# Block sums and their selection in a graph layer: two products on high and low parts, or one in full precision

**Trace summary.** One profiled execution on the slowest core, in us unless ns is written; L12 is line 12 of the kernel. 1 busy time (PEld: TensorE's weight loads), 2 busy tenths in 40 slices (PEclk: granted clock), 3 DMA queues, 4 the chain that ended last, 5 costly groups with the idle time before them and its releaser, 6 DMA issues.

```text
span 1027.0 us, 13772 instructions
## 1 busy us (share of the span) xinstructions
PE 916.8 (89%) x4807; PEld 589.5 (57%) x4807; DVE 440.8 (43%) x903; ACT 192.5 (19%) x327; POOL 745.8 (73%) x789
## 2 busy tenths in 40 slices
PE   3488988989899998989989898988989898898997
PEld 1145755655566565656656465655656565564666
DVE  5343434434444443444444354434434444443543
ACT  2221211211111121112112121211212121121121
POOL 6777777777777777777777777777777777777740
PEclk9589999999989999999999999999999999999999
DMA  8868777877777787777778778777877777777740
GB/s 299 300 194 246 236 232 227 248 235 231 245 231 234 233 248 231 231 238 242 231 231 248 232 230 243 238 229 229 248 235 229 242 238 232 229 244 238 230 142 19
DMA packets 80844, 236.68 MB, mean 230 GB/s; under 512 B 14792, under 2 KB 16590, under 8 KB 80824
## 3 DMA queue, kind: packets, MB, share of 16 engines
q0 software_dynamic: 62560, 205.05, 67.5%
q1 hardware_dynamic: 17844, 31.30, 8.4%
q10 hardware_dynamic: 420, 0.11, 0.1%
HBM read 223.59 MB, written 12.80 MB: 230 GB/s over the span
## 4 chain that ended last, share of the span: by engine, by line
POOL 54%; PE 21%; issue 18%; DMA 4%; DVE 1%; ACT 1%; ACTq 0%; POOLq 0%
POOL raw L359 54%; PE hp L1029 7%; PE y L1046 6%; PE acc L980 4%; DMA raw<-in_x_dram,idx_all 4%; PE acc L992 2%; PE turned L1015 1%; DVE rstT_lo L629 1%; PE turned L1005 1%; ACT rstT_hi L442 1%; PE y L1171 0%; PE hp L1171 0%; DMA idx_first<-in_src_dram 0%; POOL raw L365 0%; DVE rst L623 0%
## 5 line engine op out<-in xcount | busy, mean ns | idle before, releaser
L359 POOL DMA_INDIRECT raw<-in_x_dram,idx_all x780 | 743.0, 953 | 240.1 <-issue 231.5
L980 PE MATMUL acc<-raw,onehot 128*32 128x512 f32 x1564 | 201.5, 627 | 80.1 <-DMA raw<-in_x_dram,idx_all 77.3
L1029 PE MATMUL hp<-w_hi,rstT_hi 128*128 128x512 f32 (+1 forms) x392 | 164.7, 420 | 9.3 <-DVE rstT_lo L629 7.8
L1029 PE MATMUL hp<-w_hi,rstT_lo 128*128 128x512 f32 (+1 forms) x392 | 165.1, 421 | 0.0
L1029 PE MATMUL hp<-w_lo,rstT_hi 128*128 128x512 f32 (+1 forms) x392 | 157.9, 403 | 0.0
L1046 PE MATMUL y<-w_hi,hT_hi 128*128 128x512 f32 x384 | 156.8, 408 | 0.0
L980 PEld LDWEIGHTS acc<-raw,onehot 128*32 128x32 f32 x1564 | 40.3, 111 | 201.0 <-DMA raw<-in_x_dram,idx_all 118.2
L1046 PE MATMUL y<-w_hi,hT_lo 128*128 128x512 f32 x384 | 154.6, 403 | 0.0
L1046 PE MATMUL y<-w_lo,hT_hi 128*128 128x512 f32 x384 | 154.0, 401 | 0.0
L612 DVE TENSOR_TENSOR sums_lo<-acc,sums_hi 128x512 fp32r<-128x512 f32 x66 | 45.7, 692 | 247.1 <-ACT sums_hi L435 247.0
L652 DVE SCALAR_TENSOR_TENSOR hT_lo<-turned,hT_hi 128x512 fp32r<-128x512 f32 (+1 forms) x98 | 67.6, 690 | 147.3 <-ACT hT_hi L449 147.3
(11 more groups left out here) (107 smaller groups left out, 620.7 us busy)
## 6 DMA issues: line engine op xcount, KB each, us to landing
raw<-in_x_dram,idx_all POOLq DMA_INDIRECT x780, 3.8
xt<-in_x_dram SPq DMA_DIRECT2D x48, 256.0 KB
out_dram<-z SPq DMA_DIRECT2D x48, 256.0 KB, 3.8
stage<-in_L_gnn_W_dram SPq DMA_DIRECT2D x6, 512.0 KB, 10.9
hb<-in_L_gnn_W_dram SPq DMA_DIRECT2D x1, 512.0 KB, 5.6
z<-in_L_gnn_W_dram SPq DMA_DIRECT2D x1, 512.0 KB, 6.6
b1b<-in_L_gnn_b_dram SPq DMA_DIRECT2D x1, 512.0 KB, 10.3
stage<-in_dst_dram SPq DMA_DIRECT2D x1, 387.0 KB
```

Source lines behind the costliest of these rows:

```text
L359: pool.indirect_dma_start(out=raw[:, at, b, :], out_offset=None, in_=table[:, :], in_offset=bass.IndirectOffsetOnAxis(ap=idx_all[:, s:s + ...
L980: mm = pe.matmul(acc[b * QN:(b + 1) * QN, :], onehot[:, i, k, :], raw[:, at, b, :], start=(j == 0), stop=(j == max(n for n in range(DEEP) ...
L1029: mm = pe.matmul(hp[h][0:n, :], rstT[b][:, c, 0:n], w1[a][:, c, h * D:(h + 1) * D], start=(c == 0 and a + b == 0), stop=(c == TC - 1 and a ...
```

**Timings so far.**

| what | before |
|---|---|
| median of 3 runs (lowest to highest) | 1027.56 us (1027.02 to 1030.08) |
| the profiled execution: its time, its span | 1029.02 us, 1027.0 us |
| PE busy | 916.8 us (89%) |
| POOL busy | 745.8 us (73%) |
| DVE (VectorE) busy | 440.8 us (43%) |
| ACT busy | 192.5 us (19%) |
| `sums_lo` on DVE, 66 times | 45.7 us, 692 ns each |
| `sums_hi` on ACT, 66 times | 39.4 us, 597 ns each |
| mean granted TensorE clock | 0.97 |

**Task.**

```python
x: (6250, 512)   src, dst: (100000,)   W1: (512, 1024)   W2: (1024, 512)
neigh = segment_sum(x[src], dst, num_segments=6250)
rst = (1.0 + eps[0]) * x + neigh
h = maximum(rst @ W1 + b1, 0.0) @ W2 + b2
out = layernorm(x + (h + x), axis=-1)
```

**Patch.**

`sums` is one float32 tile, written by one ACT copy; `sums_lo` and its wait on VectorE are gone; `sel` is float32 and `level2` has one product for each group.

```diff
-        sums = [sb(f"sums_{s}", [P, S_RING, D], F32R) for s in ("hi", "lo")]
+        sums = sb("sums", [P, S_RING, D], F32)
-        sel = sb("sel", [P, SEL_RING, DEEP, P], F32R)
+        sel = sb("sel", [P, SEL_RING, DEEP, P], F32)
...
-            def sums_hi(t, i, free):
+            def keep_sums(t, i, free):
                 act.wait_ge(s_quad, quads_after(t))
                 if free is not None:
                     act.wait_ge(s_acc2, free)
-                act.activation(sums[0][:, i, :], acc[:, :], ACT.Copy).then_inc(s_shi, 1)
+                act.activation(sums[:, i, :], acc[:, :], ACT.Copy).then_inc(s_sums, 1)
...
-            def sums_lo(t, i):
-                dve.wait_ge(s_shi, t + 1)
-                dve.tensor_tensor(sums[1][:, i, :], acc[:, :], sums[0][:, i, :].bitcast(F32),
-                                  ALU.subtract).then_inc(s_slo, 1)
...
             def quads(t, i, odd, lap):
                 if not (type(t) is int and t == 0):
-                    pe.wait_ge(s_slo, t)
+                    pe.wait_ge(s_sums, t)
...
-                pe.wait_ge(s_slo, groups[-1][0] + 1)
+                pe.wait_ge(s_sums, groups[-1][0] + 1)
                 for g, (t, k) in enumerate(groups):
                     i = ring_of[f, len(groups) - 1 - g]
-                    for s in range(2):
-                        mm = pe.matmul(acc2[:, :], sel[:, f, g, :], sums[s][:, i, :],
-                                       start=(g + s == 0), stop=(g == len(groups) - 1 and s == 1))
+                    mm = pe.matmul(acc2[:, :], sel[:, f, g, :], sums[:, i, :],
+                                   start=(g == 0), stop=(g == len(groups) - 1))
                 mm.then_inc(s_acc2, 1)
```

More of the change, by code:

```diff
@@ L211, in build @@
         s_quad = sem("s_quad")
-        s_shi = sem("s_shi")
-        s_slo = sem("s_slo")
+        s_sums = sem("s_sums")
         s_acc2 = sem("s_acc2")
@@ L465, in step_0 @@
                 normalise(T - 1, 1)
-                sums_hi(4 * m + 1, 1, 3 * m - 1)
+                keep_sums(4 * m + 1, 1, 3 * m - 1)
                 h_hi(T, 0)
@@ L473, in step_1 @@
                     root(T - 1, 2)
-                sums_hi(4 * m + 2, 2, None if type(m) is int and m == 0 else 3 * m)
+                keep_sums(4 * m + 2, 2, None if type(m) is int and m == 0 else 3 * m)
                 if not (type(T) is int and T == 0):
@@ L478, in step_1 @@
                 h_hi(T, 1)
-                sums_hi(4 * m + 3, 3, None if type(m) is int and m == 0 else 3 * m + 1)
+                keep_sums(4 * m + 3, 3, None if type(m) is int and m == 0 else 3 * m + 1)
                 rst_hi(T + 1)
@@ L486, in step_2 @@
                 h_hi(T, 1)
-                sums_hi(4 * m + 4, 0, 3 * m + 1)
+                keep_sums(4 * m + 4, 0, 3 * m + 1)
                 rst_hi(T + 1)
@@ L505, in _ @@
             act.activation(b2p[:, :], b2b, ACT.Copy).then_inc(s_b2p, 1)
-            sums_hi(0, 0, None)
+            keep_sums(0, 0, None)
             for q in range(2, 4):
                 cut_weights(q)
-            sums_hi(1, 1, None)
+            keep_sums(1, 1, None)
             act.wait_ge(s_const, CONSTS)
@@ L526, in _ @@
             root(T - 1, 2)
-            sums_hi(4 * m + 2, 2, 3 * m)
+            keep_sums(4 * m + 2, 2, 3 * m)
             normalise(T - 1, 2)
@@ L534, in _ @@
             root(T - 1, 0)
-            sums_hi(4 * m + 3, 3, 3 * m + 1)
+            keep_sums(4 * m + 3, 3, 3 * m + 1)
             normalise(T - 1, 0)
@@ L545, in _ @@
             h_hi(T, 0)
-            sums_hi(4 * m + 5, 1, 3 * m + 2)
+            keep_sums(4 * m + 5, 1, 3 * m + 2)
             h_hi(T, 1)
@@ L682, in step_0 @@
                 scale_shift(T - 1, 1)
-                sums_lo(4 * m + 1, 1)
                 h_lo(T, 0)
@@ L698, in step_1 @@
                     take_moments(T - 1, 2)
-                sums_lo(4 * m + 2, 2)
                 if not first:
@@ L708, in step_1 @@
                 make_rst(T + 1, 1, m)
-                sums_lo(4 * m + 3, 3)
                 rst_lo(T + 1)
@@ L722, in step_2 @@
                 one_hots(4 * m + 5, 1)
-                sums_lo(4 * m + 4, 0)
                 make_rst(T + 1, 2, m)
@@ L840, in _ @@
             dve.wait_ge(s_const, CONSTS)
-            sums_lo(0, 0)
             for q in range(2, 4):
                 cut_weights(q)
-            sums_lo(1, 1)
             make_rst(0, 0, 0)
@@ L897, in _ @@
             add_bias(T, 1)
-            sums_lo(4 * m + 5, 1)
             h_lo(T, 1)
```

**Estimate beforehand.** POOL was taken to keep the pace, but the chain ending last, partly through TensorE's selection, could not shorten. To 1027 us it added 4.8 in the tail and 10 earlier, about 15, plus 1 or 2: 1044 us, range 1036 to 1060.

**Outcome.** New time over old: 1.0028, so close to no change.

The changed kernel took 1030.86 us (median of 7 runs, 1029.29 to 1031.10) beside 1027.02 us of the kernel before (7 runs, 1026.36 to 1030.08). The ratio is 1.0028, 95% interval 1.0017 to 1.0039: slower by 1.7 to 4.0 us. The two medians lie 3.8 us apart; the ratio is taken over all runs of both kernels and gives 2.9 us.

The account below looks back on a forecast made before the run.

Parts of the forecast that it names:

- the full-precision product costs more than two on parts: Selection on TensorE: one full-precision product 0.90 us against 0.46 us for a pair, about 0.44 us per group, 57 us in all.
- most of it vanishes in TensorE's waits, since POOL sets the pace: Loop: TensorE waits 77.3 us for gathers and alone would end near 1007 us, so most of the 57 us vanishes.
- the last 80 us lose 4.8 us: Last 80 us of the chain: 22 selection records, 11 groups, 5.2 us, nearly double, adding 4.8 us.
- another 10 to 20 us lie earlier, where POOL waited for TensorE: Selection on the chain before the last 80 us: another 10 to 20 us, taken at the low end as +10 us.
- the freed subtraction brings little: VectorE holds only 1% of the chain, so the 66 subtractions that go free little.
- The strongest rival: ACT's copy frees the accumulator 0.7 us sooner, POOL's 8.6 us of waits go; end at 1024 us; no separate chance given.
- hitches in TensorE's clock would add 1 or 2 us: TensorE: less slack after each hitch in its clock may add 1 or 2 us.

**Why the prediction was right in its direction and wrong in its size.**

The forecast was 1044 us, in a range of 1036 to 1060; measured were 1030.86 beside 1027.02 us. Of the chances, 0.87 stood on slower by over 0.3% and 0.08 on within 0.3%: the measured ratio of 1.0028 (1.0017 to 1.0039) lies on that edge.

The main cause of the measured loss: the 11 groups selected behind the kernel's last wait for gathers, where the chain runs almost only on TensorE. They took 9.44 us instead of 5.24, 4.2 us more. In the two traces a TensorE that no longer lost its clock just before gave back 1.6 us, which leaves 2.6 us; the times show 2.9 us (1.7 to 4.0). With full precision in nine of these groups alone, the kernel took 1030.38 us beside 1027.57; with full precision everywhere and the cost of these 11 taken out (half of their columns left out), 1025.26 us.

- **That the full-precision product costs more than two on parts: right.** It was put at 0.90 us against 0.46 and measured 0.86. The 130 groups need about 52 us more of TensorE (130 x 0.40), not 57; their busy time in the traces rose from 70.1 to 121.4 us.
- **That most of it vanishes in TensorE's waits, since POOL sets the pace: right.** From gather 48 to gather 768 POOL took 900.18 us before and 900.26 us after, 1.25 us to a gather. TensorE's wait for gathers fell by 31.0 us. Another part was paid elsewhere: TensorE's whole busy time rose by only 32.6 us (916.8 to 949.4) though the selection's rose by 51.3, so its other work took less. A steadier clock can account for much of that: its mean was 0.970 and became 0.983, by estimate 0.013 x 1027 = 13 us at full speed.
- **That the last 80 us lose 4.8 us: right in its place.** 4.2 us were measured there, before what the clock gave back.
- **That another 10 to 20 us lie earlier, where POOL waited for TensorE: wrong, and this step made the forecast of 1044 us fail.** Without its 10 us the same sum, 1027 + 4.8 and 1 or 2 for the clock, ends near 1033 us. It took the chain of waits at its word: a chain that ends last can't get shorter, so a chain with nearly doubled L992 must end later. But the handovers between TensorE and POOL in the loop were not waits. POOL is idle for 0.30 us between two gathers even where it waits for nothing (760 such gaps, 231.5 us). A gap of that ordinary length can still stand in the profile with a product of `quads` as what ended it. The gathers of the kernel before, in order of time (start, us, and in brackets the idle time before it and its releaser):

```profile
178.53 0.95 POOL L359 DMA_INDIRECT raw<-in_x_dram,idx_all  x1 [0.30 <-issue]
179.78 0.95 POOL L359 DMA_INDIRECT raw<-in_x_dram,idx_all  x1 [0.30 <-PE acc L980]
181.03 0.95 POOL L359 DMA_INDIRECT raw<-in_x_dram,idx_all  x1 [0.30 <-issue]
...
976.23 0.95 POOL L359 DMA_INDIRECT raw<-in_x_dram,idx_all  x1 [2.79 <-PE acc L980]
```

  The gap of 0.30 us at 179.78 is as long as its neighbours, whoever is named; only the last one, 2.79 us at 976, is a wait. So of the 8.6 us in 20 waits the one of 2.79 us was real, and the other 5.8 us were 19 ordinary gaps of about 0.30. The totals said so: 8.6 less 2.8 over 19 is the length of an "issue" gap. Through these gaps the chain had walked into TensorE's work, and its 15.5 us of selection ahead of the last stretch bound nothing: with full precision there the loop took 900.26 us instead of 900.18. After the change only four such gaps were put down to a product of TensorE, beside one real wait of 2.71 us in the last stretch, and the page's chain went back to POOL.
- **That the freed subtraction brings little: right.** With the subtraction put back beside the new products, and waited for, the kernel took 1030.20 us beside 1027.57, a ratio of 1.0025 where the change alone had 1.0028.
- **The strongest rival, that the chain's earlier part dissolves and POOL's 8.6 us of waits go, with an end at 1024 us: half right.** The chain did leave TensorE in the loop, but this gave nothing back, since 19 of these 20 waits were ordinary gaps and the real one stayed (2.79 us before, 2.71 after).
- **That hitches in TensorE's clock would add 1 or 2 us: wrong in sign.** With its waits partly filled TensorE kept its clock better, and in the trace the stretch behind the last wait gained 1.6 us. How much of that the timed runs gained stays open.

**What to carry to other kernels.**

Before a chain of waits is taken as a bound, look at the length of the idle time at each handover: one no longer than the engine's ordinary gap between two instructions is no sign of a wait. Here all 19 of them were coincidence, and the work upstream was not on the path. When another engine sets the pace, added work costs only where the paced stretch is over; count the operations behind the last real wait and multiply. A form that was not run would be pairs for the last tiles and full precision before them; from the run with halved columns it should end near 1026 us, by estimate (1025.26 and 0.49 for the pairs). The other question is what can be moved ahead of the last wait.

**What the runs showed of the hardware that was not expected.**

More work on TensorE gave it a faster clock. In the 60 us from 250 us on, the granted clock was 0.94 with PE busy for 53.86 us and 1.00 with 57.11 us; over the span it was 0.970 before and 0.983 after. The timed runs lean the same way: the mean was 0.983 to 0.999 in 26 runs of kernels with full precision in the loop, and 0.957 to 0.987 in 39 runs of the kernel before. Behind TensorE's last wait for gathers it was 0.72 over 6 us after an idle time of 3.27 us, and 1.00 after 1.44 us, and in the kernel before with that wait filled by 14 products it was 1.00 as well (0.79 us idle). The length of the wait alone doesn't decide it: in the kernel before, the clock was 1.00 over the 6 us behind another wait of 3.27 us, at 403 us. The Trainium skill's "TensorE: Matmul & The Clock Gate", Part 1, says that the throttled clock is the default and that activity lifts it; these rows agree. What that is worth in the times stays open: the trace with the filled wait shows 1.6 us less behind it, the timed runs 0.8 us less, with an interval that holds zero.
